# Mixture-of-experts tail behind cross-attention: tokens binned by pair of experts, final rows scattered straight to the output

### Which function is being tuned?

```python
x = x + attention(layernorm(x), ctx, ctx, mask, Wq, bq, Wk, bk, Wv, bv, Wo, bo)   # 16 heads, causal and key mask

def ffn(x, wg1, bg1, wg2, w_in, w_out):          # 8 experts, hidden 256, the two best of each token
    g = gelu(x @ wg1 + bg1)
    probs = softmax(g @ wg2)
    top_vals, top_idx = top_k(probs, 2)
    gates = zeros_like(probs).at[arange(n)[:, None], top_idx].set(top_vals)
    h = gelu(einsum('nd,edh->enh', x, w_in))
    o = einsum('enh,ehd->end', h, w_out)
    return einsum('ne,end->nd', gates, o)

x = x + ffn(layernorm(x), wg1, bg1, wg2, w_in, w_out)
```

### What does the change do?

Tokens are counted and placed by their pair of experts, of which there are 28, instead of by expert. A token's row now holds its normalised row, x1, the gates and the token's number (265 words where it had 138), and is scattered once. After the last step all tokens are routed, the 28 regions are padded by two queues, and one table of blocks is made. There are 91 blocks of 128 rows in groups of four; a block runs both experts of its pair: ScalarE copies the two experts' first weights out of a table that stays in SBUF, VectorE evacuates the transpose, and multiplies and adds both gated results to x1. GpSimd scatters the sum to the rows of the output; rows of the padding have numbers beyond its end and are not written. The second pass over the tokens, with its loads, gathers and stores, is gone.

```diff
-PARTS = 2
-SPS = (13, 3)
-FIRST = (0, 13)
-TPS = tuple(n * U * P for n in SPS)
-BT = 2
-BLK = BT * P
-REGS = tuple(n + BLK for n in TPS)
-NBS = tuple((KTOP * n + E * (BLK - 1)) // BLK for n in TPS)
-OB = (0, NBS[0])
...
+PAIRS = [(a, b) for a in range(E) for b in range(a + 1, E)]
+NP = len(PAIRS)
+BLK = P
+REG = N + BLK
+NB = (N + NP * (BLK - 1)) // BLK
+assert NB <= P
+IDLE_AT = NP * REG
+ROWS = IDLE_AT + BLK
+X1, GATE, TOK = D, 2 * D, 2 * D + E
+RW = 2 * D + E + 1
+ROUND = float(1 << 23)
...
-GB = 3
-GROUPS = [(p, b, min(GB, OB[p] + NBS[p] - b)) for p in range(PARTS) for b in range(OB[p], OB[p] + NBS[p], GB)]
-RX = 2 * GB
+RR = 4
+GB = 4
+GROUPS = [(b, min(GB, NB - b)) for b in range(0, NB, GB)]
+RX = 8
 RH = 3
-RY = 20
-assert NBS[1] <= RY
...
+        def pad_regions(engine, queue, bins):
+            for first in range(bins.start, bins.stop, NP // 4):
+                _, values = nc.values_load_multi_w_load_instructions(
+                    tails[0:1, first:first + NP // 4], engines=[engine], min_val=0, max_val=ROWS - BLK,
+                    skip_runtime_bounds_check_because="made on the chip by counting into existing regions")
+                for k in range(NP // 4):
+                    start = (first + k) * REG
+                    at = nc.s_assert_within(values[k], start, start + N,
+                                            skip_runtime_bounds_check_because="a region holds all tokens")
+                    queue.dma_start(rows_d[bass.ds(at, BLK), :], pad_c.ap()).then_inc(s_pad, 16)
...
+                sp.dma_start(wi_all[:, :, :], w_in.rearrange("e d h -> d e h")).then_inc(s_wo, 16)
...
+                    first, n = GROUPS[g]
                     _, values = nc.values_load_multi_w_load_instructions(
+                        row_table[0:1, first:first + n], engines=[mybir.EngineType.SP], min_val=0, max_val=ROWS - BLK,
                         skip_runtime_bounds_check_because="made on the chip from block numbers of existing regions")
+                    if g == 0:
+                        sp.wait_ge(s_pad, 16 * (NP + 1))
+                        for i in range(RR):
+                            sp.wait_ge(s_scat[i], 16 * U * (NS // RR))
                     for k in range(n):
                         b = first + k
                         if b >= RX:
                             sp.wait_ge(s_bt, b - RX + 1)
+                            sp.wait_ge(s_yb, b - RX + 1)
+                        sp.dma_start(xb[:, b % RX, :], rows_d[bass.ds(values[k], BLK), :]).then_inc(s_xb[b % RX], 16)
+                sp.wait_ge(s_tails, 1)
+                pad_regions(mybir.EngineType.SP, sp, PAD_SP)
+                sp.wait_ge(s_tabd, 1)
+                for g in range(len(GROUPS)):
                     load_group(g)
                 for i in range(RY):
+                    sp.wait_ge(s_ysc[i], 16 * len(range(i, NB, RY)))
...
+                    o, n = 288, 288 + U * NP
...
+                pe.wait_ge(s_res, NT)
+                gate_logits(NS - 2)
+                pe.wait_ge(s_rge, NS - 1)
+                transpose_rows(NS - 1)
+                pe.wait_ge(s_lsh, NS - 1)
+                rank_tokens(NS - 2)
+                gate_hidden(NS - 1)
+                pe.wait_ge(s_pch, CNT * (NS - 2) + 2)
+                gate_logits(NS - 1)
+                pe.wait_ge(s_lsh, NS)
+                rank_tokens(NS - 1)
+                pe.wait_ge(s_spread, 1)
+                for k in range(3):
+                    last = nc.tensor.transpose(W1[:, k * P:(k + 1) * P], spread_out[:, k, :], ident[:, :])
+                last.then_inc(s_tabp, 1)
...
+                        expert_table[0:1, first:first + n, :].rearrange("p b c -> p (b c)"),
+                        engines=[mybir.EngineType.PE], min_val=0, max_val=E - 1,
+                        skip_runtime_bounds_check_because="made on the chip, zero and one for blocks that hold no rows")
...
+                    nc.tensor.transpose(TBK[b % 2][:, 0:BLK], xb[:, b % RX, 0:D], ident[:, :]).then_inc(s_bt, 1)
                 def up(b):
+                    pe.wait_ge(s_wi, 2 * b + 2)
                     pe.wait_ge(s_bte, b + 1)
                     if b > 1:
                         pe.wait_ge(s_gl, b - 1)
+                    for j in range(2):
+                        for c in range(2):
+                            last = nc.tensor.matmul(UBK[b % 2][:, (2 * j + c) * BLK:(2 * j + c + 1) * BLK],
+                                                    wi[:, b % RH, j, c * P:(c + 1) * P], xbT[:, b % RH, :],
+                                                    start=True, stop=True)
                     last.then_inc(s_up, 1)
+                def down(b, experts):
                     pe.wait_ge(s_gl, b + 1)
                     if b > 1:
                         pe.wait_ge(s_yb, b - 1)
+                    for j in range(2):
                         for c in range(2):
+                            last = nc.tensor.matmul(DBK[b % 2][:, j * D:(j + 1) * D], hb[:, b % RH, 2 * j + c, :],
+                                                    wo[:, bass.ds(experts[j], 1), c, :].rearrange("p e d -> p (e d)"),
                                                     start=(c == 0), stop=(c == 1))
                     last.then_inc(s_dn, 1)
+                pe.wait_ge(s_wo, 32)
+                pe.wait_ge(s_tabd, 2)
+                for g, (first, n) in enumerate(GROUPS):
                     experts = experts_of(g)
+                    if g == 0:
+                        transposes(0)
+                        up(0)
+                        transposes(1)
                     for b in range(first, first + n):
                         if b + 1 < NB:
                             up(b + 1)
                         if b + 2 < NB:
                             transposes(b + 2)
+                        down(b, experts[2 * (b - first):2 * (b - first) + 2])
...
+                gate_exp(NS - 2)
+                ln2_norm(NS - 1)
+                xt2_evac(NS - 1)
+                gate_gelu(NS - 1)
+                gate_exp(NS - 1)
+                act.wait_ge(s_tails, 1)
+                pad_regions(mybir.EngineType.Activation, act, PAD_ACT)
...
+                def experts_of(g):
+                    first, n = GROUPS[g]
+                    _, values = nc.values_load_multi_w_load_instructions(
+                        expert_table[0:1, first:first + n, :].rearrange("p b c -> p (b c)"),
+                        engines=[mybir.EngineType.Activation], min_val=0, max_val=E - 1,
+                        skip_runtime_bounds_check_because="made on the chip, zero and one for blocks that hold no rows")
+                    return values
+                def copy_w_in(b, experts):
+                    if b >= RH:
+                        act.wait_ge(s_up, b - RH + 1)
+                    for j in range(2):
+                        nc.scalar.copy(wi[:, b % RH, j, :],
+                                       wi_all[:, bass.ds(experts[j], 1), :].rearrange("p e h -> p (e h)")
+                                       ).then_inc(s_wi, 1)
+                act.wait_ge(s_wo, 32)
+                act.wait_ge(s_tabd, 2)
+                for g, (first, n) in enumerate(GROUPS):
+                    experts = experts_of(g)
+                    for b in range(first, first + n):
+                        if b > 1:
+                            gelus(b - 2)
+                        copy_w_in(b, experts[2 * (b - first):2 * (b - first) + 2])
+                gelus(NB - 2)
+                gelus(NB - 1)
...
+                    nc.vector.tensor_tensor(chosen[:, :, :], left[:, :, :], probs[:, :, :], ALU.not_equal
+                                            ).then_inc(s_chosen, 1)
+                    dve.wait_ge(s_chosen, r + 1)
+                    nc.vector.tensor_tensor(coded[:, :, :], chosen[:, :, :], bits.unsqueeze(1).broadcast_to([P, U, E]),
+                                            ALU.mult).then_inc(s_coded, 1)
+                    nc.vector.tensor_tensor(rows[:, r % RR, :, GATE:GATE + E], chosen[:, :, :], probs[:, :, :], ALU.mult
+                                            ).then_inc(s_gate, 1)
+                    dve.wait_ge(s_coded, r + 1)
+                    nc.vector.reduce_sum(code[:, :], coded[:, :, :], AX).then_inc(s_code, 1)
+                    dve.wait_ge(s_code, r + 1)
+                    nc.vector.tensor_tensor(sel16[:, :, :], code[:, :].unsqueeze(2).broadcast_to([P, U, NP]),
+                                            codes.unsqueeze(1).broadcast_to([P, U, NP]), ALU.is_equal
                                             ).then_inc(s_sel, 1)
                     dve.wait_ge(s_sel, r + 1)
                 def count_tokens(r):
                     dve.wait_ge(s_rank, r + 1)
+                    run = run_s[:, :]
+                    nc.vector.tensor_tensor(rank[:, :, :], YB[:, 288:288 + U * NP].rearrange("p (u e) -> p u e", e=NP),
+                                            run.unsqueeze(1).broadcast_to([P, U, NP]), ALU.add
```

(142 more changed lines are left out.)

509 lines of the change are left out of this document (79 added, 430 removed).

### Where does the old version spend its time?

The page is one execution under the profiler, slowest core; times in us unless marked ns, Lnnn a source line. Parts: engine busy times, 40 slices in busy tenths (PEclk is TensorE's granted clock), DMA queues, the critical chain, the costliest instruction groups (busy, mean ns, idle before and its releaser), DMA issues.

```text
span 762.3 us, 17286 instructions
## 1 busy us (share of the span) xinstructions
PE 567.0 (74%) x6054; PEld 386.6 (51%) x6054; DVE 463.8 (61%) x1511; ACT 352.8 (46%) x606; POOL 358.7 (47%) x438
## 2 busy tenths in 40 slices
PE   3588988988898898889888676362777868779800
PEld 1245654545554554555454365362666757668700
DVE  4478998887977887797868753252223223223374
ACT  2255876866666685666756343221222222224300
POOL 4122236474455546445633356565555565550075
PEclk9999999999999999999989769596898897889955
DMA  3363122122212212211110343242644443445498
GB/s 90 71 201 82 44 59 74 28 68 64 61 32 58 68 35 61 62 34 29 33 42 9 83 131 100 68 130 76 170 117 128 128 128 109 122 118 170 137 365 288
DMA packets 74470, 73.80 MB, mean 97 GB/s; under 512 B 22032, under 2 KB 61840, under 8 KB 74096
## 3 DMA queue, kind: packets, MB, share of 16 engines
q1 hardware_dynamic: 64160, 53.86, 26.5%
q0 software_dynamic: 8640, 18.37, 6.8%
q10 hardware_dynamic: 1584, 0.46, 0.2%
HBM read 44.99 MB, written 27.70 MB: 95 GB/s over the span
## 4 chain that ended last, share of the span: by engine, by line
PE 56%; issue 19%; DVE 11%; SPq 7%; POOL 4%; DMA 2%; ACT 1%; another core or an unknown queue 1%; ACTq 0%; POOLq 0%; DVEq 0%
PE probs_t L633 12%; PE bank L644 10%; PE probs_t L477 6%; PE scores L463 6%; SPq L281 4%; PE bank L495 4%; DVE smax L863 3%; PE bank L490 3%; POOL sm L1381 3%; PE scores L467 3%; DVE sm L867 3%; PE scores L624 3%; PE bank L504 2%; PE bank L443 2%; PE bank L534 2%
## 5 line engine op out<-in xcount | busy, mean ns | idle before, releaser
L1318 POOL DMA_INDIRECT routed_rows<-rows,pos x128 | 126.1, 985 | 136.6 <-DVE pos L963 94.1
L633 PE MATMUL probs_t<-xbT,wi 128*128 128x256 f32 x312 | 100.2, 450 | 76.1 <-issue 76.1
L1354 POOL DMA_INDIRECT expert_rows_by_token<-yb,token_row x118 | 113.0, 957 | 90.9 <-DVE token_row L1212 46.3
L1218 DVE TENSOR_TENSOR yb<-bank,gate 128x256 f32<-128x256 f32 x78 | 33.1, 425 | 182.2 <-PE bank L644 94.1
L810 ACT ACTIVATE hb<-probs_t 128x512 f32<-128x512 f32 x78 | 46.6, 597 | 163.5 <-PE probs_t L633 95.2
L633 PEld LDWEIGHTS probs_t<-xbT,wi 128*128 128x128 f32 x312 | 61.8, 220 | 89.2 <-issue 80.8
L863 DVE TENSOR_REDUCE smax<-scores 128x16 f32<-128x1024 f32 x64 | 78.0, 1219 | 40.7 <-PE scores L467 36.8
L771 ACT ACTIVATE pt<-probs_t 128x1024 f32<-128x1024 f32 x64 | 65.5, 1023 | 79.6 <-PE probs_t L477 76.4
L644 PE MATMUL bank<-wo,hb 128*128 x624 | 93.0, 298 | 0.0
L463 PE MATMUL scores<-kx,qT 64*64 64x512 f32 x512 | 73.9, 644 | 20.0 <-DMA kx<-kT 10.7
L644 PEld LDWEIGHTS bank<-wo,hb 128*128 128x128 f32 x624 | 86.7, 215 | 0.1
(11 more groups left out here) (131 smaller groups left out, 874.5 us busy)
## 6 DMA issues: line engine op xcount, KB each, us to landing
xb<-routed_rows SPq DMA_DIRECT2D x78, 138.0 KB
wi<-w_in SPq DMA_DIRECT2D x78, 128.0 KB
kx<-expert_rows_by_token SPq DMA_DIRECT2D x26, 256.0 KB
ctx_in<-ctx_t SPq DMA_DIRECT2D x16, 256.0 KB
x_all<-x SPq DMA_DIRECT2D x16, 256.0 KB
kx<-kT SPq DMA_DIRECT2D x256, 16.0 KB
out<-x_all SPq DMA_DIRECT2D x16, 256.0 KB
expert_rows<-yb SPq DMA_DIRECT2D x19, 128.0 KB, 2.0
```

The source lines that it names most:

```text
L633: last = nc.tensor.matmul(UBK[b % 2][:, c * BLK:(c + 1) * BLK], wi[:, b % RX, c * P:(c + 1) * P], xbT[:, b % RH, :], start=True, stop=True)
L1318: nc.gpsimd.indirect_dma_start(out=rows_d, out_offset=bass.IndirectOffsetOnAxis(ap=pos[:, buf, k, u:u + 1], axis=0), in_=rows[:, buf, u, : ...
L1354: nc.gpsimd.indirect_dma_start(out=tok_d, out_offset=bass.IndirectOffsetOnAxis(ap=token_row[:, b % RY, u:u + 1], axis=0), in_=yb[:, b % RY ...
```

### What were the times without the change?

| what | before |
|---|---|
| time, median of 3 runs (lowest to highest) | 757.35 us (752.66 to 759.09) |
| profiled execution: its own time, span of the profile | 764.19 us, 762.3 us |
| mean granted TensorE clock | 0.891 of full speed |
| busy: TensorE, VectorE, ScalarE, GpSimd | 567.0, 463.8, 352.8, 358.7 us |
| GpSimd scatters to the regions (L1318) | 128 of 985 ns |
| GpSimd scatters by token (L1354), gathers (L1381) | 118 of 957 ns, 24 of 1025 ns |
| up matmuls (L633), down matmuls (L644) | 312 records, 624 records |

### What happened to the run time?

Run time went down by 17.3%.

| | before | after |
|---|---|---|
| time, median (lowest to highest) | 757.99 us (752.66 to 759.09) | 625.84 us (624.58 to 628.84) |
| ratio, 95% interval | | 0.8274 (0.8225 to 0.8323) |
| span of the profile | 762.3 us | 622.8 us |
| mean granted TensorE clock | 0.891 | 0.959 |
| last projection of attention starts | 449.1 us | 397.3 us |

The profile falls by 139.5 us. That is 7 us more than the fall of the medians (132 us), as the profiled execution of the kernel before took 764.19 us and lay above its median. 16 us of it are won up to the first up matmul, where attention ends 52 us earlier and a new bubble of 37 us follows; 94 us in the block loop (271 to 177 us); 30 us in the tail (41 to 12 us).

What follows compares the result with a forecast made beforehand. It took three stages in series to bound the kernel: attention, block loop, and a tail with TensorE idle. First block at 485 us + loop 237 + tail 5 = 727 us, range 685 to 785.

Steps and rivals of the forecast that it cites:

- a first block at 485 us: Start of the block loop: 450 us before, less 10 us of attention, plus 45 us of bubble.
- a loop of 237 us: Block loop after the change: 91 blocks in place of 78, each taken at 2.6 us.
- a tail of 5 us: After the block loop: one scatter and its landing remain, about 5 us.
- Attention becomes 10 us shorter.: Attention: half the dispatch scatters, each 0.96 to 0.99 us of GpSimd, against a few added DVE links; 10 us off.
- A bubble of 45 us between attention and the first block.: Before the first block: last routing, eight scatters, 28 padding stores and some 17 linked DVE operations in series add 45 us.
- A block costs 2.6 us.: Block loop: 1.9 us at best, taken as 2.6 for one scatter, eight expert numbers a group and two weight copies.
- The tail of 42 us goes, 5 stay.: After the loop: the last scatter goes to the output, so gathering and summing from 720 to 762 us goes, about 5 stay.
- The strongest way to a slower end, stalls from register loads,: Block loop: register loads at group starts cause the stalls; blocks stay at 3.3 us or more, end 790 us; slower 0.26.

### Why was the prediction wrong in size, and what won the time?

The prediction was 727 us, 685 to 785, faster with a chance of 0.62. The direction was right; the measured 625.84 us lies far below the range. Its sum had a first block at 485 us, a loop of 237 us and a tail of 5 us. In the profile of 622.8 us these are 434, 177 and 12 us. So two terms failed, by 51 and 60 us, and the tail was missed by 7 us the other way.

The main cause of the outcome: runs of scatters (indirect DMAs) that GpSimd issues one right behind the other hold TensorE up, and the change leaves hardly any beside TensorE's work. In the kernel before, a block issued two, GpSimd fell behind, and after four in a row, in one place read closely, TensorE's results reached VectorE 2.7 us late. With one of a block's two scatters left out, the kernel before took 693.29 us instead of 762.5, and a block 2.09 us instead of 3.35. With eight scatters of token rows a step put back into the attention of the changed kernel, four, two and two in a row as before the change, attention ended at 446.3 us instead of 397.3 and the whole took 683.11 us.

Step by step:

- *Attention becomes 10 us shorter.* This step failed; it was 52 us (last projection at 449.1 and 397.3 us). I counted the scatters that go by GpSimd's own 0.96 to 0.99 us each, and took 10 us for them that no row proved; GpSimd had time to spare (busy for 62 of 120 us). The price is what they do to TensorE: in 120 us the kernel before got 18 tiles through and the changed one 21, which is 26.7 and 22.9 us a step of four tiles. With the eight scatters put back in four pairs it was 20 tiles, with a run of four among them 18: the length of a run matters, not only the number.
- *A bubble of 45 us between attention and the first block.* This held: 37 us, from 397.3 to 434.2 us. 17 us of it are the padding, 14 stores on each of two queues, from 413.7 to 430.9 us with its landing.
- *A block costs 2.6 us.* This step failed; it was 1.88 us, which is the best case that I had named (1.9). I had let a part of the stalls of the kernel before stay, since one scatter a block stays, registers to load go from three to eight a group and ScalarE copies weights. TensorE's register loads were not what stalled it: without them the kernel before took 761.76 us beside 762.5, with the same 13 gaps. Nor were the weights that it loaded for every block: without them it took 757.89 us. Nor the bytes of the scatters: with one scatter of twice the width in place of two it took 699.38 us beside 766.25. Halving the number of scatters brought a block to 2.09 us, where the old kernel took 2.06 us with none. In the changed kernel a single one each 1.88 us, with 0.9 us of rest, did no harm that shows: TensorE was idle for 1.3 us in 160, and ScalarE with its copies was busy for 25 of 40 us.
- *The tail of 42 us goes, 5 stay.* It went from 41 to 12 us; that is 30 us of the gain where I had 37. The last scatter is issued at 613.1 us, and the span ends 9.7 us later.
- *The strongest way to a slower end, stalls from register loads,* had a condition that did not hold, as the same run without register loads on TensorE shows.

What the granted clock did follows from this, as the trace reads, and is no cause of its own, though it adds to what a gap costs. In the loop of the kernel before, each fall of the granted clock came behind a gap and not ahead of it; here one gap by single microseconds (window, length, TensorE busy, its weight loads, VectorE, ScalarE, GpSimd, clock, DMA share, GB/s):

```profile
624.00:625.00 1.00, 0.85 (x8) 0.66 (x6) 0.00 (x0) 0.00 (x0) 0.69 (x2) 1.00 0.85 258
625.00:626.00 1.00, 0.00 (x0) 0.00 (x0) 0.00 (x0) 0.60 (x1) 0.69 (x2) 1.00 0.21 66
626.00:627.00 1.00, 0.01 (x1) 0.04 (x1) 0.00 (x0) 0.38 (x1) 0.76 (x1) 0.99 0.82 197
627.00:628.00 1.00, 1.00 (x3) 0.82 (x4) 0.00 (x0) 0.00 (x0) 0.93 (x1) 0.50 0.51 148
```

TensorE first stands still, with GpSimd at work and little else (ScalarE for 1 us of the two), and then finds the lower level (0.50: 1.2 of 2.4 GHz). Over 560 to 680 us the clock averaged 0.86; with one scatter a block it was 1.00 from 520 to 640 us.

Where the 94 us of the loop come from is an estimate from these figures. The 78 blocks of the kernel before, at the 2.06 us that one took from 700 to 720 us with no scatter, would be 161 us; its loop took 271. Of these 110 us, 73 are the gaps behind block scatters (the last of these came at 610.2 us instead of 682.9 when half were left out). The rest, some 37 us, lies mostly between 450 and 520 us, where the kernel before issued the scatters of the token rows of its last two steps, eight in a row each, between blocks; TensorE stood still for 14.7 and 13.4 us in these two runs. In the changed kernel these all come ahead of the loop. That this part has the same cause is read from the trace; it was not undone by itself. The changed loop, with 91 blocks, takes 177 us, 16 more than 161, and so 94 of the 110 us are won. Left open is what in TensorE is held. Its records also stop in the middle of groups whose instructions wait for no other engine: in attention of the kernel before, beside a run of four scatters from 310.9 to 315.7 us, sixteen matmuls of one group stand as thirteen and three, 0.35 us apart. So its instructions, its signals or its operands may be late.

```profile
311.78 1.04 PE L495 MATMUL bank<-pt,ones_s 128*32 128x128 f32 x13
313.18 0.43 PE L495 MATMUL bank<-pt,ones_s 128*32 128x128 f32 x3 [0.35 <-issue]
```

### What carries over to other kernels?

Count a GpSimd scatter by what runs of it do to TensorE and not by its microsecond on GpSimd: where several stand 0.3 us apart in the trace, look whether the other engines start again when the run ends. Here one wide scatter a block was cheaper than two narrow ones (699.38 us against 766.25), and eight scatters a step in pairs between other work were cheaper than the same eight with four in a row (665.6 us against 683.11). Work that avoids them may be worth a bubble and more blocks: here 37 us of bubble and 13 blocks more were paid back by a shorter attention and by blocks of 1.88 us, where they had taken 3.35 beside scatters.

### What did the runs show of the hardware?

- Runs of indirect DMAs issued by GpSimd 0.30 us apart stop TensorE's progress although the DMA engines are not full: in a run of 14 in the kernel before, from 467 to 485 us, TensorE was busy for 6.2 of 18 us at a DMA share of 0.34, and for none of the 4 us from 474 to 478 us at a share of 0.20. Spaced by 0.9 us in the loop of the changed kernel they do not: TensorE was idle for 1.3 us in 160.
- A scatter of 128 rows takes GpSimd the same time at 512 and 1024 bytes a row (957 and 959 ns). The Trainium skill, "DMA: Bandwidth & Descriptors", section "SWDGE vs HWDGE vs iDMA", says that GpSimd writes a pair of descriptors per DMA operation into rings that lie in SBUF; a time that does not grow with the bytes of a row agrees with it.
- VectorE's 128x1024 maximum does not run slower beside more scatters: it took 1224 ns in the kernel before and 1223 ns in the changed one (medians of 64, the longest 1226 in both). What VectorE loses there is waiting for TensorE: 11.1 us ahead of this maximum between 240 and 360 us of the kernel before.
